# Compares of the edge pass as scalar_tensor_tensor with a tile of ones in a fused two-part GNN kernel

## The chip, the cores and the metric

The kernel runs on one core of a Trainium2 chip, as one launch. The metric is the device time of that core in microseconds (us), the median of several executions.

## The reference

A graph of 3750 nodes with 256 features and 63,750 edges (src, dst, sorted by dst; self loops are among them), each edge with one of 8 relation types. Two blocks, each with a layer norm and a relu ahead of it and its result added to x:

```python
h = relu(layernorm(x))
# block 1: relational graph attention, 4 heads of 64
feat = einsum('ni,rhid->rnhd', h, conv_weights)          # 8 relations
el, er = (feat[type, src] * attn_l[type]).sum(-1), (feat[type, dst] * attn_r[type]).sum(-1)
alpha = softmax of leaky_relu(el + er, 0.2) over the edges of each dst
x = x + segment_sum(alpha * feat[type, src], dst) + h_bias
h = relu(layernorm(x))
# block 2: three layers of mean aggregation, then a linear layer
h = h @ W_in + b_in
for l in range(3):
    agg = segment_sum(h[src], dst) / max(deg, 1)
    h = relu(agg @ W_agg[l] + h @ W_self[l] + b_hid[l])
x = x + h @ W_out + b_out
```

## The kernel before, in words

The work runs in five parts on the five engines of one core: PE (matmuls), DVE (vector), ACT (activations), POOL (GpSimd, here the gathers) and SP (DMA queue).

1. Setup (to about 150 us, with part 2): the edge lists are loaded, codes and positions of the edges are worked out, masks are stored.
2. Layer norm of x and transposes.
3. Feature stage (about 150 to 590 us): per block of 128 nodes, PE computes the features of all relations, ACT evicts them and stores them to `feat_tab` in DRAM.
4. **Edge pass** (about 595 to 1450 us): 42 steps of 12 tiles of 128 edges each (`SUBS = 42`, `U = 12`). Per step POOL gathers 12 tiles of rows from `feat_tab` by the indices in `fidx_i` (L1077, an indirect DMA each) into a ring of three groups; DVE adds the scores (`score`, L1405, which waits for the gathered rows), scans for the maxima (`scan`, `carry`, `shift`), ACT takes the exponentials, DVE and ACT scale the rows, PE sums them with one-hot matrices (`onehots`, L1456, made by DVE). After every fifth or sixth step the results of a chunk of 512 nodes are finished (`part`, L1504 to L1515 on DVE).
5. Aggregation (from about 1450 us to the end): three layers that multiply with the count table as a dense matrix, bound by PE.

The **count table** `a_tab` holds, for each pair of nodes, how many edges join them. It is made in windows of 16 of its rows (128 partitions: 16 rows times 8 blocks of 512 columns), while parts 3 and 4 run: 151 windows (`W1`) in the feature stage, 2 (`W2`) per step in the edge pass, 235 that matter in all. A window takes 4 tiles of edges (`DEPTH = 4`). For each tile `window_dve` (L226) makes two one-hot matrices in f16: `code` (L233, 128 columns, compared with `rel`) and `other` (L234, 512 columns, compared with `col_t`). Each compare is one DVE instruction with a scalar per partition. `window_pe` (L244) multiplies the two, `window_act` (L252) evicts the sum, `window_sp` (L260) stores it. `window_dve` waits for `rel` and for free slots of its ring of 8.

The order of a step on DVE is written out by hand in `step` (L1468): score of the next step, the last one-hots of this one, scan, turned one-hot (L1381), `shift_codes` for both windows (L223), carry, one-hots, shift, one-hots, then the first window (L1490), `scale` (L1465), the second window (L1493) and `select` (L1386, L1390, L1394). POOL's only wait per quarter of a group is for PE's sum of the group three steps back (L1086). All engines wait at the head of the block for `s_in`, which counts the memsets at L1352 to L1357.

Of the kernel before, what the change touches and what calls it, by code (L numbers as in the profile page):

```python
# [25 lines left out]
F16 = mybir.dt.float16  # L26
I16 = mybir.dt.int16
I32 = mybir.dt.int32
ALU = mybir.AluOpType
# [3 lines left out]
P = 128  # L33
# [27 lines left out]
WK, CQ = 16, 512  # L61
# [35 lines left out]
def gnn_kernel(nc, x, src, dst, etype, conv_w, attn_l, attn_r, h_bias, w_in, b_in, w_agg, w_self,  # L97
               b_hid, w_out, b_out, out):
    ctx = ExitStack()
    with ctx:  # L100
# [5 lines left out]
        def sb(name, shape, dt=FP32):  # L106
            return gat.enter_context(nc.sbuf_tensor(name, shape, dt))
# [58 lines left out]
        code_t, col_t = sb("code_t", [P, T]), sb("col_t", [P, T])  # L166
# [5 lines left out]
        iota_w = sb("iota_w", [P, P])  # L172
        iota_p = sb("iota_p", [P, 1])
        iota_c = sb("iota_c", [P, CQ], F16)
        hb_b = sb("hb_b", [P, F])
        bin_c = sb("bin_c", [P, K2])
        bout_b = sb("bout_b", [P, F])
# [11 lines left out]
        rel = sb("rel", [P, 8, DEPTH])  # L189
# [3 lines left out]
        code = side[:, 0:512].bitcast(F16).rearrange("p (s n) -> p s n", s=RING)  # L193
        other = side[:, 512:2560].bitcast(F16).rearrange("p (s n) -> p s n", s=RING)
# [10 lines left out]
        def tile_starts(dve, first, many):  # L205


            if not starts_held:
                starts_held.extend(dve.alloc_register(f"tiles{k}") for k in range(max(BLOCK_W)))
            regs = starts_held[0:many]  # L210
            dve.load(regs, lo_i[0:1, bass.ds(first, many)])
            return [dve.snap(r, min_val=0, max_val=T - DEPTH) for r in regs]

        built = Build(*[nc.alloc_semaphore(a) for a in ("pair_free", "pair_ready", "window_evicted")])
# [3 lines left out]
        def shift_codes(dve, first, los):  # L218


            dve.wait_ge(built.pair, first * DEPTH + 1)
            for k, lo in enumerate(los):
                dve.tensor_scalar(rel[:, k, :], code_t[:, bass.ds(lo, DEPTH)], win_f[:, bass.ds(first + k, 1)], None,  # L223
                                  ALU.subtract).then_inc(s_rel, 1)

        def window_dve(dve, w, par, k, lo):  # L226


            dve.wait_ge(s_rel, w + 1)
            dve.wait_ge(built.free, w * DEPTH + DEPTH)  # L230
            for j in range(DEPTH):
                s = par * DEPTH + j
                dve.tensor_scalar(code[:, s, :], iota_c[:, 0:P], rel[:, k, j:j + 1], None, ALU.is_equal)  # L233
                dve.tensor_scalar(other[:, s, :], iota_c[:, :], col_t[:, bass.ds(lo + j, 1)], None, ALU.is_equal  # L234
                                  ).then_inc(built.pair, 1)

        def window_pe(pe, w, par, bank, evicted):

# [69 lines left out]
        with nc.Block() as block:  # L308
            @block.sync
            def _(sp):  # L310
                sp.wait_ge(s_pad, 4)
                for a, buf in zip((dst, dst, src, etype), raw):
                    sp.dma_start(buf[:, 0:3, :], a[0:3 * P * P].rearrange("(c p j) -> p c j", c=3, p=P)
                                 ).then_inc(s_rl, 16)
                    sp.dma_start(buf[0:whole, 3, :], a[3 * P * P:E - rest].rearrange("(p j) -> p j", j=P)
                                 ).then_inc(s_rl, 16)
                    sp.dma_start(buf[whole:whole + 1, 3, 0:rest],
                                 a[E - rest:E].rearrange("(o j) -> o j", o=1)).then_inc(s_rl, 16)
# [378 lines left out]
        hi, lo, many, upto, none, over = [stg[0:1, 5200 + 256 * i:5200 + 256 * i + NTW] for i in range(6)]  # L697
# [346 lines left out]
        def at(s):  # L1044

            return s // G, s % G
# [22 lines left out]
        with nc.Block() as block:  # L1069
# [33 lines left out]

            @block.scalar
            def _(act):
                act.wait_ge(s_in, 7)
                for slot in range(2):
                    act.sem_inc(s_stored[slot], 16)
                w = 0
# [102 lines left out]

            @block.tensor
            def _(pe):
                pe.wait_ge(s_in, 7)
                w = 0
                for b in range(NBLK):
                    for cc in range(4):
# [132 lines left out]
            def _(dve):  # L1351
# [3 lines left out]
                dve.memset(a_row[:, :], -BIG).then_inc(s_in, 1)  # L1355
                dve.memset(d_row[:, :], -BIG).then_inc(s_in, 1)
                dve.memset(fac[:, :], 1.0).then_inc(s_in, 1)  # L1357
                dve.wait_ge(s_in, 6)
                dve.sem_inc(built.free, RING)
                dve.sem_inc(built.pair, 1)  # L1360
                dve.sem_inc(built.evicted, 2)
# [5 lines left out]
                w = 0  # L1367
                for b in range(NBLK):
                    many = BLOCK_W[b]
                    los = tile_starts(dve, w, many)  # L1370
                    shift_codes(dve, w, los)
                    for k in range(many):
                        window_dve(dve, w + k, (w + k) % 2, k, los[k])
                    w += many

                tiles_of = lambda i, j, q, n: bass.ds(num(i, j, U, q * QT), n)
# [91 lines left out]
                def step(i, j, last=False):  # L1468
                    nxt, then = after(i, j, 1), after(i, j, 2)
                    if not isinstance(i, int):  # L1470
                        dve.tensor_copy(dcol[:, j:j + 1], dsel[:, bass.ds(num(i, j, 1, 0), 1)]).then_inc(s_dc, 1)
                    if not last:
                        score(*nxt)
                    onehots(i, j, NQT - 1)
                    if not last:
                        scan(*nxt)
                    if inside(*then):
                        make_turned(*then)
                    w = window_no(i, j, 0)
                    los = tile_starts(dve, w, W2)  # L1480
                    shift_codes(dve, w, los)
                    if not last:
                        carry(*nxt)
                        onehots(*nxt, 0)
                        shift(*nxt, now=(i, j))
                        onehots(*nxt, 1)
                    else:
                        dve.wait_ge(s_cd, num(*nxt, 1, 1))
                        bring(i, j)
                    window_dve(dve, w, window_pair(i, j, 0)[0], 0, los[0])  # L1490
                    if not last:
                        scale(*nxt)
                    window_dve(dve, window_no(i, j, 1), window_pair(i, j, 1)[0], 1, los[1])  # L1493
                    if inside(*then):
                        select(*then)
# [35 lines left out]

            @block.sync
            def _(sp):
                sp.wait_ge(s_in, 7)
                sp.dma_start(h_tab.rearrange("(b p) f -> p b f", p=P), outs[:, 0:1, :].to_broadcast([P, NP // P, RW])
                             ).then_inc(s_hz, 16)
                sp.dma_start(a_tab[NREAL * P:NTW * P, :].rearrange("(w p) c -> p w c", p=P),
# [90 lines left out]
                with when(sp, 3):  # L1628
                    load_dst(*at(2))
                    for s in range(SUBS):  # L1630
                        i, j = at(s)
# [419 lines left out]
```

## Time and profile before

| | us |
|---|---|
| median of 3 runs | 2551.33 (2548.22 to 2555.97) |
| the profiled execution, its own time | 2551.76 |
| its span, first to last instruction | 2549.9 |

| engine | busy us | share of the span |
|---|---|---|
| PE | 2109.2 | 83% |
| DVE | 1399.5 | 55% |
| ACT | 709.9 | 28% |
| POOL | 681.9 | 27% |

Busy time is the time in which an engine has an instruction under way that counts as work. The share is a mean over stages of quite different make: POOL is busy in the setup and in the edge pass alone, the last 1050 us are nearly all PE. For a change in the edge pass the rows of that stretch are to be read. In the rows "issue" is idle time in which the engine waited for nothing that the profile shows. On DVE an instruction's reported end lies up to 0.1 us behind the start of the next, so the time it takes away from the engine is read from start to start.

### The profile page before, as it was taken

What the parts mean: (1) busy time and instruction counts of PE and PEld (TensorE: products, weight loads), DVE (VectorE), ACT (ScalarE), POOL (GpSimd) and SP (SyncE); (2) the same over time, 40 slices, a digit from 0 to 9 for tenths busy, and PEclk for the clock granted to TensorE, in tenths of its full rate; (3) what the DMA queues carried; (4) which work ended last, traced back from release to release, by engine and by line L of the source; (5) the groups of instructions that cost most, each with busy time, mean ns of one, the idle gap of its engine ahead of it and who ended that gap; (6) DMA issues with size and microseconds to landing.
All of it is one profiled execution on the core that took longest, in us unless ns stands there. A gap on an engine that the chain in (4) does not pass through costs nothing. (4 is left out here: it accounts for less than half of the span.)

```text
span 2549.9 us, 30015 instructions
## 1 busy us (share of the span) xinstructions
PE 2109.2 (83%) x9258; PEld 1140.3 (45%) x9259; DVE 1399.5 (55%) x3828; ACT 709.9 (28%) x2133; POOL 681.9 (27%) x549
## 2 busy tenths in 40 slices
PE   2257878784887878887888659999989999999999
PEld 1233333333544555555555324444544444544445
DVE  5756666663768787878877458888721011100001
ACT  0223433332445465555555320000001000000000
POOL 3200000005888887878886000000000000000000
PEclk9689999996777898878988879999999999999999
DMA  5043333335445554555545142223132222333332
GB/s 147 19 152 119 121 119 120 121 121 161 131 125 147 141 164 137 160 138 160 162 132 132 63 134 82 80 81 90 53 94 88 86 90 83 91 100 112 112 103 79
DMA packets 249426, 290.29 MB, mean 114 GB/s; under 512 B 53217, under 2 KB 212134, under 8 KB 248998
## 3 DMA queue, kind: packets, MB, share of 16 engines
q1 hardware_dynamic: 195166, 181.12, 23.5%
q0 software_dynamic: 24192, 67.12, 10.0%
q10 hardware_dynamic: 29896, 39.99, 4.4%
q8 instruction: 78, 1.28, 0.2%
q14 instruction: 94, 0.77, 0.1%
HBM read 201.20 MB, written 86.96 MB: 113 GB/s over the span
## 5 line engine op out<-in xcount | busy, mean ns | idle before, releaser
L1917 PE MATMUL PS<-a_sb,y_sb 128*128 128x512 f16 (+2 forms) x4320 | 874.4, 363 | 44.0 <-DVE y_sb L1993 31.4
L1077 POOL DMA_INDIRECT work<-feat_tab,fidx_i x504 | 641.0, 1272 | 652.1 <-issue 647.7
L1917 PEld LDWEIGHTS PS<-a_sb,y_sb 128*128 128x128 bf16 (+1 forms) x4320 | 407.9, 98 | 510.1 <-issue 70.0
L244 PE MATMUL PS<-side 128*128 128x512 f16 x940 | 271.6, 415 | 133.9 <-ACT side L252 121.9
L1139 ACT ACTIVATE work<-work 128x64 f32<-128x64 f32 x1344 | 332.6, 335 | 0.0
L234 DVE TENSOR_SCALAR side<-iota_c,col_t 128x512 f16<-128x512 f16 x940 | 325.2, 346 | 0.0
L233 DVE TENSOR_SCALAR side<-iota_c,rel 128x128 f16<-128x128 f16 x940 | 232.5, 247 | 135.8 <-PE PS L244 135.8
L1286 PE MATMUL PS<-work,stg 128*128 128x260 f32 x1008 | 304.4, 454 | 1.8 <-ACT work L1139 1.8
L2007 DVE TENSOR_TENSOR mean<-PS,rdeg 128x1024 f32<-128x1024 f32 (+1 forms) x24 | 27.2, 1135 | 416.0 <-PE PS L1917 415.7
L1859 ACT ACTIVATE hT<-mean,bh_c 128x512 f32<-128x512 f32 (+1 forms) x48 | 30.3, 678 | 789.4 <-DVE mean L2011 789.4
L1286 PEld LDWEIGHTS PS<-work,stg 128*128 128x128 f32 x1008 | 216.0, 226 | 61.1 <-issue 16.4
L244 PEld LDWEIGHTS PS<-side 128*128 128x128 f16 x940 | 89.6, 107 | 319.8 <-ACT side L252 203.1
L1226 PE MATMUL PS<-wbuf,hT 128*128 128x512 f32 x480 | 226.8, 595 | 0.0
L252 ACT ACTIVATE side<-PS 128x512 f16<-128x512 f32 x235 | 136.2, 593 | 124.2 <-PE PS L244 99.5
L1970 DVE TENSOR_REDUCE dpart<-a_sb 128x512 f32<-128x2560 f16 (+1 forms) x40 | 167.1, 4177 | 1.0
L1236 PE MATMUL PS<-er_win,stg 128*128 128x32 f32 x1008 | 132.0, 291 | 20.9 <-DVE stg L1381 20.9
L1236 PEld LDWEIGHTS PS<-er_win,stg 128*128 128x128 f32 x1008 | 126.9, 207 | 24.0 <-DVE stg L1381 21.8
L1116 ACT ACTIVATE stg<-PS 128x512 f32<-128x512 f32 x120 | 71.6, 597 | 225.1 <-PE PS L1226 225.1
L1226 PEld LDWEIGHTS PS<-wbuf,hT 128*128 128x128 f32 x480 | 92.0, 192 | 75.4 <-issue 58.2
L1244 PE MATMUL PS<-ident,sc 128*48 128x128 f32 x42 | 14.9, 355 | 98.6 <-DVE sc L1407 98.6
L2017 DVE TENSOR_TENSOR left<-PS,y_sb 128x1024 f32<-128x1024 f32 (+1 forms) x16 | 18.5, 1158 | 140.7 <-ACT y_sb L1864 140.7
L1456 DVE TENSOR_TENSOR stg<-iota_w,dstloc 128x512 f32<-128x512 f32 x126 | 86.0, 683 | 1.4
(243 smaller groups left out, 1562.5 us busy)
## 6 DMA issues: line engine op xcount, KB each, us to landing
a_sb<-a_tab SPq DMA_DIRECT2D x126, 640.0 KB, 4.4
feat_tab<-stg ACTq DMA_DIRECT2D x120, 260.0 KB, 2.1
a_tab<-side SPq DMA_DIRECT2D x235, 128.0 KB, 1.7
stg<-dst_tab SPq DMA_DIRECT2D x42, 384.0 KB, 3.8
work<-feat_tab,fidx_i POOLq DMA_INDIRECT x504, 3.1
h_tab<-outs SPq DMA_DIRECT2D x42, 130.0 KB, 2.2
h_tab<-outs SPq DMA_DIRECT2D x1, 4160.0 KB, 15.8
stg<-h_tab SPq DMA_DIRECT2D x8, 520.0 KB, 5.0
```

The costliest lines, as they stand in the source:

```text
L233: dve.tensor_scalar(code[:, s, :], iota_c[:, 0:P], rel[:, k, j:j + 1], None, ALU.is_equal)
L234: dve.tensor_scalar(other[:, s, :], iota_c[:, :], col_t[:, bass.ds(lo + j, 1)], None, ALU.is_equal).then_inc(built.pair, 1)
L244: pe.matmul(PS[:, bank, :], code[:, s, :], other[:, s, :], start=(j == 0), stop=(j == DEPTH - 1)).then_inc(built.free, 1)
L252: act.activation(counts[:, par, :], PS[:, bank, :], ACT.Copy).then_inc(built.evicted, 1)
L1077: pool.indirect_dma_start(out=ring[:, s, 0:FE], out_offset=None, in_=feat_tab[:, :], in_offset=bass.IndirectOffsetOnAxis(ap=idx, axis=0)). ...
L1139: ins = act.activation(a, a, ACT.Copy, scale=ring[:, s, F + h:F + h + 1])
L1226: mm = pe.matmul(PS[:, cc, :], hT[:, k, b * P:(b + 1) * P], wc[:, k, cc * 512:(cc + 1) * 512], start=(k == 0), stop=(k == K2 - 1))
L1236: mm = pe.matmul(PS[:, ERB, u * RH:(u + 1) * RH], onehotT[:, u * P:(u + 1) * P], er_win[:, :], start=True, stop=True)
L1286: mm = pe.matmul(PS[:, OUTS[j], 0:EXT], onehot[:, t, :], ring[:, j * U + t, 0:EXT], start=(t == 0), stop=(t == U - 1), skip_group_check=True)
L1456: dve.tensor_tensor(onehot[:, q * QT:(q + 1) * QT, :], iota_w[:, :].unsqueeze(1).to_broadcast([P, QT, P]), dstloc[:, tiles_of(i, j, q, QT) ...
L1917: mm = pe.matmul(SUMS(ug, n)[:, f, :], y_sb[l % 2][0:rows_of, kb, s, f * P:(f + 1) * P], a_sb[0:rows_of, load % SLOTS, kb % KB, 0:n], star ...
L1970: dve.tensor_reduce(to[:, 0:n], a_sb[:, load % SLOTS, :, 0:n].rearrange("p k c -> p c k"), AX.X, ALU.add).then_inc(s_dp, 1)
```

## The change

In the edge pass the two compares of a pair are made by `scalar_tensor_tensor`: (iota is_equal scalar) times a tile of ones, `one_h`, a new f16 tile of 128x512, set once by a memset at the head of the block. The result is the same 0 or 1. In the feature stage `window_dve` is called with `fast=True` and keeps `tensor_scalar`. The memset adds one to the count `s_in` that all engines wait for.

```diff
+        one_h = sb("one_h", [P, CQ], F16)
...
-        def window_dve(dve, w, par, k, lo):
+        def window_dve(dve, w, par, k, lo, fast=False):
...
             for j in range(DEPTH):
                 s = par * DEPTH + j
-                dve.tensor_scalar(code[:, s, :], iota_c[:, 0:P], rel[:, k, j:j + 1], None, ALU.is_equal)
-                dve.tensor_scalar(other[:, s, :], iota_c[:, :], col_t[:, bass.ds(lo + j, 1)], None, ALU.is_equal
-                                  ).then_inc(built.pair, 1)
+                if fast:
+                    dve.tensor_scalar(code[:, s, :], iota_c[:, 0:P], rel[:, k, j:j + 1], None, ALU.is_equal)
+                    dve.tensor_scalar(other[:, s, :], iota_c[:, :], col_t[:, bass.ds(lo + j, 1)], None, ALU.is_equal
+                                      ).then_inc(built.pair, 1)
+                else:
+                    dve.scalar_tensor_tensor(code[:, s, :], iota_c[:, 0:P], rel[:, k, j:j + 1], one_h[:, 0:P],
+                                             ALU.is_equal, ALU.mult)
+                    dve.scalar_tensor_tensor(other[:, s, :], iota_c[:, :], col_t[:, bass.ds(lo + j, 1)], one_h[:, :],
+                                             ALU.is_equal, ALU.mult).then_inc(built.pair, 1)
...
@@ block.scalar, block.tensor, block.sync
-                act.wait_ge(s_in, 7)
+                act.wait_ge(s_in, 8)
...
@@ block.vector
+                dve.memset(one_h[:, :], 1.0).then_inc(s_in, 1)
-                dve.wait_ge(s_in, 6)
+                dve.wait_ge(s_in, 7)
...
@@ feature stage
-                        window_dve(dve, w + k, (w + k) % 2, k, los[k])
+                        window_dve(dve, w + k, (w + k) % 2, k, los[k], fast=True)
```

The calls in `step` (L1490, L1493) stay as they are and so take the new branch.

## Rows read from the trace of the kernel before

**Rows 1.** Windows: busy us of each engine (x instructions), granted clock, DMA; edge pass.

```profile
595.00:1392.00 797.00, 633.31 (x2854) 413.60 (x2854) 611.41 (x1942) 414.86 (x1546) 641.04 (x504) 0.82 0.53 147
```

**Rows 2.** POOL's gathers, L1077: least/median/longest ns, first and last start; idle before.

```profile
L1077 POOL DMA_INDIRECT work<-feat_tab,fidx_i x504: 942/946/3402, 595.2 to 1390.8; - x168
...
  issue: 647.7, 497
  PE PS L1286: 4.4, 7
```

**Rows 3.** Timeline of DVE: start us, duration us; the step before.

```profile
914.42 0.24 DVE L233 TENSOR_SCALAR side<-iota_c,rel 128x128 f16<-128x128 f16 x1
```

**Rows 4.** Timeline of DVE, 928.7 to 934: both windows of a step.

```profile
928.73 0.24 DVE L233 TENSOR_SCALAR side<-iota_c,rel 128x128 f16<-128x128 f16 x1
928.89 0.34 DVE L234 TENSOR_SCALAR side<-iota_c,col_t 128x512 f16<-128x512 f16 x1
...
930.43 1.21 DVE L1465 TENSOR_TENSOR work<-work 128x1024 f32<-128x1024 f32 x1
931.56 0.24 DVE L233 TENSOR_SCALAR side<-iota_c,rel 128x128 f16<-128x128 f16 x1
...
933.26 0.25 DVE L1386 TENSOR_TENSOR tmask<-typ_t,iota_w 128x96 f32<-128x96 f16 x1
933.54 0.56 DVE L1390 TENSOR_TENSOR tsel<-PS,tmask 128x384 f32<-128x384 f32 x1
```

**Rows 5.** Timeline of POOL, the same stretch.

```profile
929.04 1.59 POOL L1077 DMA_INDIRECT work<-feat_tab,fidx_i  x1 [0.30 <-issue]
930.93 3.40 POOL L1077 DMA_INDIRECT work<-feat_tab,fidx_i  x1 [0.30 <-issue]
934.64 0.95 POOL L1077 DMA_INDIRECT work<-feat_tab,fidx_i  x1 [0.30 <-issue]
```

**Rows 6.** DVE's first instruction of a step that reads gathered rows, L1405; its idle time.

```profile
L1405 DVE TENSOR_TENSOR sc<-work,er_sel x42: 223/244/269, 623.8 to 1395.9; 128x48 f32<-128x48 f32 x42
...
  DMA work<-feat_tab,fidx_i: 67.8, 21
```

**Rows 7.** Groups by form, DVE: count | busy us, mean ns | idle before.

```profile
L234 DVE TENSOR_SCALAR side<-iota_c,col_t 128x512 f16<-128x512 f16 x940 | 325.2, 346 | 0.0
L233 DVE TENSOR_SCALAR side<-iota_c,rel 128x128 f16<-128x128 f16 x940 | 232.5, 247 | 135.8 <-PE PS L244 135.8
L1450 DVE SCALAR_TENSOR_TENSOR top<-mk,cd,top 48x128 f32<-48x128 f32 x42 | 14.4, 344 | 1.5
L609 DVE SCALAR_TENSOR_TENSOR hT<-hT 128x512 f32<-128x512 f32 x1 | 0.7, 693 | 4.7 <-PEq L377 4.7
L223 DVE TENSOR_SCALAR rel<-code_t,win_f 128x4 f32 x235 | 38.2, 224 | 16.9 <-DVE side L234 7.9 <-issue 6.9 <-DVE top L1417 0.8
L1504 DVE TENSOR_SCALAR rden<-stg 128x16 f32<-128x16 f32 x8 | 1.3, 165 | 0.0
L1352 DVE MEMSET outs<- 128x780 f32 x1 | 0.7, 708 | 5.5 <-PEq L130 5.5
```

**Rows 8.** Timeline of DVE at the start of the pass.

```profile
629.39 0.68 DVE L1456 TENSOR_TENSOR stg<-iota_w,dstloc 128x512 f32<-128x512 f32 x1
629.99 1.21 DVE L1465 TENSOR_TENSOR work<-work 128x1024 f32<-128x1024 f32 x1
631.12 0.23 DVE L1405 TENSOR_TENSOR sc<-work,er_sel 128x48 f32<-128x48 f32 x1
```

**Rows 9.** Timeline of POOL, the same stretch.

```profile
629.86 2.33 POOL L1077 DMA_INDIRECT work<-feat_tab,fidx_i  x1 [0.30 <-issue]
```

**Rows 10.** Timeline of DVE: the work of a chunk, its first row and the row behind it.

```profile
991.04 0.16 DVE L1504 TENSOR_SCALAR rden<-stg 128x16 f32<-128x16 f32 x1
...
1000.51 0.23 DVE L1405 TENSOR_TENSOR sc<-work,er_sel 128x48 f32<-128x48 f32 x1
```

More of the change, by code:

```diff
@@ L1214, in _ @@
             def _(pe):
-                pe.wait_ge(s_in, 7)
+                pe.wait_ge(s_in, 8)
                 w = 0
@@ L1533, in _ @@
             def _(sp):
-                sp.wait_ge(s_in, 7)
+                sp.wait_ge(s_in, 8)
                 sp.dma_start(h_tab.rearrange("(b p) f -> p b f", p=P), outs[:, 0:1, :].to_broadcast([P, NP // P, RW])
```

## The prediction

> **What bounds the kernel now.** I read the window table of the edge pass first, then POOL's gathers as a group, then one step of the pass in the timelines of DVE and POOL. In the window table of 595 to 1392 us the reader is to see that no engine is full by its busy time: PE 633 of 797 us, DVE 611, POOL 641 [rows 1]. The group of the gathers says what the busy time hides. There are 504 of them, from 595.2 to 1390.8 us. Before nearly every one (497) POOL is idle for "issue", which is its own overhead and no wait, and only 4.4 us in all went to waiting for PE [rows 2]. 641 us over 504 is 1.27 us each; the pass of 797 us over 504 is 1.58, so 0.30 to 0.31 us lie between two. **POOL is the bound of the edge pass**: 12 gathers of 1.58 us are 18.97 us per step, and 42 steps are 797 us. DVE needs less: the step whose first window build begins at 914.42 and ends at the next one at 928.73 takes 14.31 us without a wait of DVE [rows 3, 4]. The other steps end in DVE's wait for the gathered rows, 67.8 us in 21 waits at L1405 [rows 6].
>
> A gather alone takes 942 to 946 ns (least and median), so 0.95 + 0.30 = 1.25 us, 15.0 us per step. The other 3.9 us per step are delay. The timelines show of what. In the step at 928.73 the compares of the first window (L233, L234, back to back) run 1.70 us, then L1465 1.13 us, then the second window's, then L1386 without a gap, and only before L1390 (933.54, after L1386's end at 933.51) DVE has a small gap [rows 4]. The gather that starts at 929.04 takes 1.59 us and the one at 930.93 takes 3.40: it ends at 934.33, 0.82 us after L1386 ended; the next takes 0.95 again [rows 5]. So a gather that meets this chain is held by it until DVE has a gap, and the two together lose 0.64 + 2.45 = 3.1 us of the 3.9. One gather gets through in the first window, one waits out the rest.
>
> **The change part by part.** The feature stage keeps tensor_scalar (`fast=True`), so its 151 windows cost what they did. In the edge pass 42 x 2 windows x 4 pairs = 336 pairs of compares become scalar_tensor_tensor (STT below). No instruction is moved; one memset is added, and the count that the engines wait for at the block's head is one higher.
>
> *The memset of `one_h`* (128x512) stands ahead of the whole stage: a memset of 780 columns took 708 ns [rows 7], so 512 are at most that and, in proportion, 0.5 us. All engines wait for it: **+0.5 us**.
>
> *The price of an STT.* A pair now occupies DVE for 1.70 / 4 = 0.425 us (starts at 928.73, 928.89, and the end of the run at 930.43 [rows 4]); the rows' own means, 247 and 346 ns [rows 7], are 0.08 us longer each, since the next one starts before the end of the last. An STT of 128 columns with a pointer scalar took 344 ns, one of 512 with a plain number 693 ns (both f32); a pointer adds 224 - 165 = 59 ns (L223 against L1504), so 512 with a pointer is 752 [rows 7]. All of these are f32. No row shows an STT on f16, so the price has two ends. If f16 gains nothing, a pair is 0.344 + 0.752 - 0.16 = 0.94 us, **+0.51**. If it runs two columns where f32 runs one, the column part ((752 - 344) / 384 = 1.06 ns) halves: 276 + 480 - 160 = 0.60 us, +0.17. A gain would need an STT under the tensor_scalar's own 4-columns-at-a-time form (0.26 ns a column: 99 ns more for 384 more columns [rows 7]), and no row with two tensors comes near that, so nothing lies below the lower end but a rival of 3 in 100 (E). I take the upper end: the rows that are STT are the nearest to the operation. Per step that is 8 x 0.51 = **+4.1 us on DVE**.
>
> The Trainium skill (Vector Engine (DVE) Microarchitecture Reference, section 5.1, Performance modes) lists the operations for which the faster modes are enabled as copy, cast, tensor_scalar and tensor_tensor; STT is not among them, so by it the upper end holds. No row of this trace has STT on f16.
>
> *What it does to the gathers.* DVE itself has room: 14.31 + 4.1 = 18.4 us is still below POOL's 18.97. The question is what POOL does meanwhile. An STT with `one_h` reads two tensors from SBUF, as L1456, L1465, L1405 and L1386 do. The start of the pass has such a chain without one compare in it: L1456, L1465 and L1405 follow each other without a gap from 629.39 to 631.35, and the gather that starts at 629.86 takes 2.33 us and ends at 632.19, 0.84 after that chain's end [rows 8, 9]. It was not let in at either seam. So two-tensor operations hold a gather off as the compares do, and a chain of them until its first gap. After the change the chain window, L1465, window, L1386 is 4.78 + 2 x 4 x 0.51 = 8.9 us in place of 4.78 (928.73 to 933.51). I take it that as many gathers get through in it as now: one. Then POOL's step becomes longer by just what the chain becomes longer, **42 x 4.1 = +172 us**; DVE, at 18.4 of the new 23.1 us, waits for gathers at L1405 in most steps. Nothing covers this, since POOL has no other slack. ACT, PE and the table's stores have longer to do the same work and cost nothing; if POOL's delay went away, DVE would be next.
>
> The last stage (from about 1450 us) and the feature stage don't change. **Sum**: 172 + 0.5 = +172.5 us on the profiled execution's 2551.76 us, which stands 0.4 us from the median of the runs (2551.33): **2724 us**, +6.8%.
>
> **The rivals.**
>
> *A, the port is free.* STT lets gathers through, between or under its instructions. Then a gather costs 1.25 us and POOL's step falls to some 16 us, and DVE bounds the pass. From the first L1405 to the last are 772.1 us for 41 steps [rows 6], with six times the work of a chunk, 9.5 us on DVE (991.04 to 1000.51 [rows 10]). DVE's floor is 41 x 18.4 + 57 = 811 us, +39, and +4.1 for the step behind the last: **2595 us**. Between this and the forecast every further gather that slips through a step's chain takes 42 x 1.25 = 52 us off. For it: one gather gets in between compares already [rows 5]. Against it: rows 8 and 9. The Trainium skill (SBUF — State Buffer, Who interferes with whom) has a rule on this side: outside the two-port modes a DVE instruction with two SBUF inputs takes only the read interface that it shares with GpSimd, while writing DMA descriptors needs the write interface (marked as inferred there), so by it tensor_scalar would block the gathers and STT would not. The gather at 629.86 disagrees.
>
> *B, nothing gets through.* Longer instructions leave no opening, and the gather of the first window waits too. That is 1.25 us per step more, +52: **2777 us**.
>
> *C, faster.* The STT on f16 does two columns at a time and the port is free. DVE's step is 14.31 + 8 x 0.17 = 15.7, its floor 41 x 15.7 + 57 = 701 us, 71 less than 772; POOL at about 16 us x 42 = 672 is under it. **2483 us**. The mechanism decides at the point where DVE's floor is what the pass takes now: (772 - 57) / 41 - 14.31 = 3.1 us a step, a pair of 0.82 us. Above that no freedom of POOL can make it faster. It needs both of my choices to be wrong.
>
> *D*, f16 at two columns with gathers held as now: 42 x 1.4 = +57, **2609 us**.
>
> *E*, the STT takes the compares' fast form and costs the same: 2552 us. Nothing in the rows has an STT near that.
>
> **How the numbers follow.** Forecast 0.46; A, with the cases between it and the forecast, 0.29; B 0.08; C 0.08; D 0.06; E 0.03. About 0.3% is what a measurement of this kernel can tell from no change, 8 us. All but C and E are above it: slower 0.88, with 0.09 for faster and 0.03 for the same. The range goes from A's floor to B, 2590 to 2785 us, and leaves out C and E.
>
> **What would show it.** In the profile after, the two compares as SCALAR_TENSOR_TENSOR of about 344 and 750 ns, each window build 3.7 us long; the chain to L1390 without a gap, 8.9 us; a gather of 6 to 8 us in each step, ending 0.8 us after L1386; POOL's mean at about 1.6 us with hardly a wait for PE; steps of 23 us with DVE waiting at L1405. POOL waiting for PE in most steps, steps of 18.4 us and gathers under 1.3 us on average would be A; compares of 276 and 480 ns would be C or D. Feature-stage windows that change would make the reading of the diff wrong.

## The result, and the profile after

The changed kernel takes **2794.7 us** (median of 8 runs, 2785.2 to 2797.8) against 2550.9 us (8 runs of the kernel before beside it): ratio 1.095, 95% interval 1.094 to 1.097, or **244 us slower**. The forecast was 2724 us, with a range to 2785. The sign was right, and it is the wait of the gathers that pays for the change; how many gathers share that wait was wrong, and the time lies above the range.

The window table of the edge pass after, from the first gather's start to the last one's end (columns as in [rows 1]):

```profile
598.00:1629.00 1031.00, 715.39 (x2854) 438.62 (x2854) 769.96 (x1942) 421.85 (x1562) 877.35 (x504) 0.69 0.40 114
```

The pass takes 1031 us where it took 797 [rows 1]: 234 of the 244 us. The same count of matmuls (2854) and gathers (504) is spread over more time. PE's busy time grows as well, by 82 us at a granted clock of 0.69 where it was 0.82, but POOL hardly waits for PE (the row below), so that is not what sets the length of the pass. DVE's busy time grows by 159 us, POOL's by 236, and POOL's is what the pass has grown by. The gathers as a group, least, median and longest in ns, and the first read of gathered rows on DVE, which is L1413 now (lines behind the change have moved by 7 or 8):

```profile
L1084 POOL DMA_INDIRECT work<-feat_tab,fidx_i x504: 942/946/10328, 598.3 to 1627.9; - x168
...
  issue: 649.7, 493
  PE PS L1293: 3.4, 11
...
  DVE sc L1413: 130.2, 27
```

Least and median are what they were [rows 2], the longest is 10.3 us where it was 3.4. POOL still waits for nobody (3.4 us), and DVE waits for it twice as long (130.2 us against 67.8 [rows 6]). A step of the timeline of DVE (start us, duration us), with both windows:

```profile
1063.24 0.34 DVE L239 SCALAR_TENSOR_TENSOR side<-iota_c,rel,one_h 128x128 f16<-128x128 f16 x1
1063.50 0.73 DVE L241 SCALAR_TENSOR_TENSOR side<-iota_c,col_t,one_h 128x512 f16<-128x512 f16 x1
...
1066.94 1.21 DVE L1473 TENSOR_TENSOR work<-work 128x1024 f32<-128x1024 f32 x1
1068.08 0.34 DVE L239 SCALAR_TENSOR_TENSOR side<-iota_c,rel,one_h 128x128 f16<-128x128 f16 x1
...
1071.78 0.24 DVE L1394 TENSOR_TENSOR tmask<-typ_t,iota_w 128x96 f32<-128x96 f16 x1
1072.05 0.56 DVE L1398 TENSOR_TENSOR tsel<-PS,tmask 128x384 f32<-128x384 f32 x1
```

and POOL in the same stretch:

```profile
1061.99 0.95 POOL L1084 DMA_INDIRECT work<-feat_tab,fidx_i  x1 [0.30 <-issue]
1063.24 9.60 POOL L1084 DMA_INDIRECT work<-feat_tab,fidx_i  x1 [0.30 <-PE PS L1293]
1073.14 0.95 POOL L1084 DMA_INDIRECT work<-feat_tab,fidx_i  x1 [0.30 <-issue]
```

A window takes 3.70 us (1063.24 to 1066.94; 1.70 before [rows 4]), the chain from the first compare to the end of L1394 8.78 us (4.78 before). The reader is to see the one gather of 9.60 us: it starts with the chain and ends at 1072.84, 0.82 us after L1394's end, the same 0.82 us as before [rows 4, 5]. But where two gathers shared the chain before, only this one is in it. 40 of the 504 gathers take over 9 us, one in nearly every step.

The rest of the 244 us: from the last gather's start to the end of the span it is 1167.1 us where it was 1159.1, 8 us more, which is the last two steps' compares at 4 us each, now with no gather left. The first gather starts 3.1 us later (598.3 against 595.2), but in the experiments that start lies anywhere from 595.7 to 600.2, with and without `one_h`, so the price of its memset can't be read from it.

### The profile page after: what moved, and what is told of

Same layout as the page of the kernel before. It is cut to its first block and busy times, and to the rows that moved or that the text cites. A ratio compares the mean times of both kernels' runs of the same rounds, so it can differ in the third digit from the quotient of the medians.

```text
span 2795.0 us, 30016 instructions
## 1 busy us (share of the span) xinstructions
PE 2200.7 (79%) x9258; PEld 1170.2 (42%) x9259; DVE 1566.9 (56%) x3829; ACT 713.3 (26%) x2133; POOL 918.1 (33%) x549
## 5 line engine op out<-in xcount | busy, mean ns | idle before, releaser
L1084 POOL DMA_INDIRECT work<-feat_tab,fidx_i x504 | 877.4, 1741 | 653.0 <-issue 649.7
L251 PE MATMUL PS<-side 128*128 128x512 f16 x940 | 320.3, 445 | 192.0 <-ACT side L259 106.7
L1293 PE MATMUL PS<-work,stg 128*128 128x260 f32 x1008 | 327.2, 481 | 1.8 <-ACT work L1146 1.1
L1293 PEld LDWEIGHTS PS<-work,stg 128*128 128x128 f32 x1008 | 231.5, 242 | 67.1 <-issue 15.9
L241 DVE SCALAR_TENSOR_TENSOR side<-iota_c,col_t,one_h 128x512 f16<-128x512 f16 x336 | 247.3, 736 | 0.0
L235 DVE TENSOR_SCALAR side<-iota_c,rel 128x128 f16<-128x128 f16 x604 | 151.6, 251 | 135.5 <-PE PS L251 135.5
L236 DVE TENSOR_SCALAR side<-iota_c,col_t 128x512 f16<-128x512 f16 x604 | 210.5, 349 | 0.0
L1138 ACT ACTIVATE work<-PS 128x48 f32<-128x48 f32 x42 | 8.9, 211 | 407.6 <-PE PS L1268 407.5
```

The source lines that it names most:

```text
L241: dve.scalar_tensor_tensor(other[:, s, :], iota_c[:, :], col_t[:, bass.ds(lo + j, 1)], one_h[:, :], ALU.is_equal, ALU.mult).then_inc(built ...
L251: pe.matmul(PS[:, bank, :], code[:, s, :], other[:, s, :], start=(j == 0), stop=(j == DEPTH - 1)).then_inc(built.free, 1)
L1084: pool.indirect_dma_start(out=ring[:, s, 0:FE], out_offset=None, in_=feat_tab[:, :], in_offset=bass.IndirectOffsetOnAxis(ap=idx, axis=0)). ...
L1293: mm = pe.matmul(PS[:, OUTS[j], 0:EXT], onehot[:, t, :], ring[:, j * U + t, 0:EXT], start=(t == 0), stop=(t == U - 1), skip_group_check=True)
```

## The experiments

Each was timed beside the kernel before on the same chip; the ratio is to that. "Excess" is what the 504 gathers took above 0.945 us each, "wait" what POOL waited for PE (busy time and idle row of the group of gathers). The kernel before has 165 us of excess and 4 of wait, the changed one 401 and 3.

| run | compares in the edge pass | us | ratio, 95% | excess | wait |
|---|---|---|---|---|---|
| e1 | tensor_scalar, wait per pair | 2531.4 | 0.991 (0.990 to 0.993) | 72 | 70 |
| e2 | STT, wait per pair | 2703.1 | 1.058 (1.056 to 1.060) | 79 | 220 |
| e3 | small one STT | 2631.2 | 1.031 (1.029 to 1.033) | 246 | 2 |
| e4 | STT, memset per pair | 2675.0 | 1.047 (1.046 to 1.049) | 193 | 91 |
| e5 | tensor_scalar, memset per pair | 2486.1 | 0.975 (0.972 to 0.977) | 92 | 19 |
| e6 | tensor_scalar, fixed columns | 2553.0 | 1.000 (0.999 to 1.001) | 167 | 4 |
| e7 | STT, one memset per step | 2755.2 | 1.080 (1.078 to 1.081) | 349 | 13 |
| e8 | tensor_scalar, small one 512 wide | 2632.2 | 1.033 (1.031 to 1.035) | 241 | 5 |
| e9 | large one STT | 2704.4 | 1.060 (1.059 to 1.062) | 305 | 4 |
| e10 | STT, short tensor_tensor per pair | 2815.4 | 1.103 (1.101 to 1.106) | 418 | 3 |
| e11 | STT, 6 semaphore increments per pair | 2777.1 | 1.088 (1.086 to 1.090) | 378 | 2 |
| e12 | tensor_scalar, memset per compare | 2483.8 | 0.974 (0.972 to 0.977) | 47 | 49 |
| e13 | tensor_scalar, 3 increments per pair | 2543.5 | 0.995 (0.993 to 0.997) | 158 | 2 |
| e14 | STT, 16 increments per pair | 2896.5 | 1.133 (1.131 to 1.135) | 68 | 403 |

### e1 and e2: a wait behind each pair

```diff
# behind the compare of 512 columns, edge pass only
+                    dve.wait_ge(built.pair, w * DEPTH + (j + 2))
```

> The kernel before, with one thing more: in the edge pass DVE waits for its own semaphore after each pair of compares, so that it has a short gap after each pair (the compares stay tensor_scalar). Gap theory (a gather is held off by DVE instructions of the holding kind only as long as they follow each other without a gap): a gather gets in at the next gap, at most 0.5 us away. The chain of two windows grows by 8 x 0.12 = 1.0 us to 5.8, but four to five gathers pass in it where it was one and a bit; POOL's step falls from 18.97 to about 17.4 us, the pass by 66 us: 2485 us, between 2465 (DVE's floor) and 2510. Rival (a gap this short, with the next holder right behind it, is no opening; what lets a gather in is something else): POOL's step grows by the 1.0 us of the chain, +42 us: 2593 us, gathers of 3.4 us and more stay.

> The changed kernel with the same wait after each pair of scalar_tensor_tensor. Gap theory: the gathers of 9.6 us vanish, none waits longer than a pair (1 us) or L1465's place (1.2 us); DVE becomes the bound with 14.3 + 8 x 0.62 = 19.3 us a step, 41 x 19.3 + 57 = 848 us for the pass from the first score to the last, +76 on before: 2630 us, between 2610 and 2660. Rival (two-tensor instructions on 16-bit data keep POOL off by what they are, gap or none): each step grows by another 1.0 us, 2795 + 40 = 2835 us.

In both the long gathers are gone (median 948 and 947 ns, and excess of 72 and 79 us), so **a gap of DVE is an opening, for STT as for tensor_scalar**. Both rivals fall. Both sizes missed on the same side, 46 and 73 us: POOL is no longer the bound (it waits 70 and 220 us for PE), and my floor for DVE left out that DVE itself waits for PE in its chain, such as 1.36 us ahead of the copy of the ends (into `a_row`) and 1.11 us ahead of `bring` in one step of e1. From the first score of the pass to the last these waits are 63 us in e1 and 67 in e2, and the kernel before has 64 us of them too. With them the floors (41 steps, and 57 us for the chunks) come to 746 and 915 us, where 750 and 909 were measured.

### e3 and e9: one part of the change alone

```diff
# e3: the compare of 512 columns stays; e9: the compare of 128 columns stays
-                    dve.scalar_tensor_tensor(..., one_h[...], ALU.is_equal, ALU.mult)
+                    dve.tensor_scalar(..., None, ALU.is_equal)
```

> Only the compare of 128 columns as scalar_tensor_tensor, the one of 512 stays tensor_scalar: the chain of a step grows by 8 x 0.09 = 0.8 us instead of 4. Length theory (one gather gets through the first window as in the kernel before, and only the chain's length counts): POOL's step 18.97 + 0.8, +32 us: 2583 us. Rival (the one gather that gets in between two tensor_scalar in the kernel before finds no opening once scalar_tensor_tensor stand among them): one gather waits the whole chain of 5.6 us, step 15.0 + 0.9 + 5.4 = 21.3 us, +100 us: 2650 us, with one gather of about 6.4 us in each step and none of 3.4.

> Only the compare of 512 columns as scalar_tensor_tensor, the one of 128 stays tensor_scalar: the other part of the change alone. A pair is 0.16 + 0.66 = 0.82 us, the chain of a step 4.8 + 8 x 0.40 = 7.9 us. If again no gather gets through, step 15.0 + 0.9 + 7.8 = 23.7 us, 2551 + 42 x 4.7 = 2750 us, with one gather of 8.8 us per step. Rival (the small tensor_scalar leaves the opening of the kernel before): 2698 us, one gather less delayed.

e3 went by its rival, 2631 us for 2650: the small compare grew by 0.10 us only, and the gather that got in is held as well. POOL in e3, one step:

```profile
1001.65 6.50 POOL L1084 DMA_INDIRECT work<-feat_tab,fidx_i  x1 [0.30 <-PE PS L1293]
```

So a third of the slowdown comes with an operation that costs DVE 34 us over the pass (336 x 0.10). e9 went by its rival too, 2704 us for 2698. The head of one chain of e9, DVE and then POOL:

```profile
892.61 0.24 DVE L239 TENSOR_SCALAR side<-iota_c,rel 128x128 f16<-128x128 f16 x1
892.77 0.73 DVE L240 SCALAR_TENSOR_TENSOR side<-iota_c,col_t,one_h 128x512 f16<-128x512 f16 x1
893.44 0.24 DVE L239 TENSOR_SCALAR side<-iota_c,rel 128x128 f16<-128x128 f16 x1
```

```profile
892.65 1.67 POOL L1083 DMA_INDIRECT work<-feat_tab,fidx_i  x1 [0.30 <-PE PS L1292]
894.63 6.78 POOL L1083 DMA_INDIRECT work<-feat_tab,fidx_i  x1 [0.30 <-issue]
```

One gather ends at 894.32, 0.88 us behind the start of the second small compare (893.44), though nothing but compares runs there, and the next one waits to the end of the chain. It is so in 25 of the steps; in 13 others a gather gets in at the head of the chain and the next one waits 7.6 us. The two parts alone, +78 and +154 us, add up to 232 of the 244: nearly the whole.

### e8: what closes the opening of the kernel before

```diff
+        code_w = sb("code_w", [P, RING, CQ], F16)
...
-                dve.tensor_scalar(code[:, s, :], iota_c[:, 0:P], rel[:, k, j:j + 1], None, ALU.is_equal)
+                dve.tensor_scalar(code_w[:, s, :], iota_c[:, :], rel[:, k, j:j + 1], None, ALU.is_equal)
```

> The kernel before with tensor_scalar throughout, but in the edge pass the compare of 128 columns is made 512 wide (into a tile of its own, of which PE reads the first 128), so that a pair takes 0.52 us from start to start instead of 0.425, the same as in e3, without a two-tensor instruction. Rate theory (the opening in the first window is there only at the shorter rate; what closed it in e3 was the 0.1 us per pair): one gather of 6.5 us per step as in e3, 2631 us. Kind theory (it is scalar_tensor_tensor that closes it, tensor_scalar of any length leaves it): one gather gets through, only the chain is 0.8 us longer, +34 us, 2586 us, gathers of about 1.9 and 3.9 us.

2632.2 us, within 1 us of e3, and the same long gather. DVE's row and POOL's of one step:

```profile
895.76 0.34 DVE L235 TENSOR_SCALAR code_w<-iota_c,rel 128x512 f16<-128x512 f16 x1
896.03 0.34 DVE L238 TENSOR_SCALAR side<-iota_c,col_t 128x512 f16<-128x512 f16 x1
...
901.10 0.24 DVE L1390 TENSOR_TENSOR tmask<-typ_t,iota_w 128x96 f32<-128x96 f16 x1
```

```profile
895.68 6.48 POOL L1081 DMA_INDIRECT work<-feat_tab,fidx_i  x1 [0.31 <-issue]
```

**There is no two-tensor instruction among these compares.** What e3 and e8 share is a compare of 128 columns that takes 0.26 us from start to start where it took 0.16, and that closes the opening, whatever the kind of the compare. The kind theory falls: here an STT and a tensor_scalar of the same length are alike for a gather. But the rate theory fails too as I put it, by the pair: in e9 a pair takes 0.83 us, twice what it takes in the kernel before, and the opening is still there, with the small compare at 0.16 us.

### e4, e5, e7, e10, e12: a short instruction in the chain

```diff
# e4 (changed kernel), e5 (kernel before): behind each pair; e7: once per step, ahead of L1465; e12: behind each compare; n: a new column each time
+                        dve.memset(nop_c[:, n:n + 1], 0.0)
# e10 (changed kernel): behind each pair
+                        dve.tensor_tensor(nop_c[:, n:n + 1], iota_w[:, 0:1], ones[:, 0:1], ALU.mult)
```

> The changed kernel with a memset of one column (nothing reads it) after each pair in the edge pass, and no wait. Theory of kinds (the memset reads nothing and is no holder, so at the seam before it a waiting gather gets in, without any gap): as with the gaps, no gather above 2 us; DVE is the bound with 18.3 + 8 x 0.08 = 19.0 us a step: 2615 us, between 2600 and 2650. Rival (only an idle DVE lets a gather in, and a queue of DVE instructions of any kind holds it): the chain grows by 0.6 us, 2795 + 27 = 2822 us, gathers of about 10 us.

> The kernel before (tensor_scalar), with the one-column memset after each pair of compares in the edge pass. If what e4 showed holds for any chain (a memset is an opening for POOL and takes no time from DVE), gathers of 3.4 us vanish as in e1, but without the 0.12 us that the wait costs each pair: DVE's step stays at 14.3 us, POOL's falls to 16.7 us (e1's excess of 72 us over the pass), the pass from 797 to about 730 us: 2485 us, between 2470 and 2515. Rival (at the compares' short rate the sequencer can't issue the memsets in time, so they cost what e1's waits cost): 2530 us.

> The changed kernel with a single memset of one column per step, behind the last compare of the first window, ahead of L1465. Count theory (each opening in the chain lets one gather through, and each gather let through takes its 1.25 us off POOL's step): 42 x 1.25 = 52 us less than the changed kernel, 2742 us; in place of one gather of 9.6 us one of about 4.5 and one of about 5.5. Rival (what counts is the length of the longest stretch without an opening, 5.1 us in place of 8.8): step 15.0 + 0.9 + 5.0 = 20.9 us, 2795 - 42 x 3.6 = 2644 us.

> The changed kernel with a tensor_tensor of one column, both inputs in SBUF (nothing reads its result), after each pair in the edge pass: as short as e4's memset, but of the kind that holds gathers off. Short theory (an opening is there behind any instruction that is shorter than the time the sequencer needs to issue the next one, so that DVE catches up with its queue; the kind doesn't matter): gathers get through as in e4, none above 3 us, 2675 us plus up to 30 us for the 8 short instructions: 2675 to 2710 us. Kind theory (the memset was an opening because it reads nothing): none gets through, the chain grows by 0.6 us: 2820 us.

> e5 with the one-column memset behind every compare, not only behind every pair. If openings are what the pass still lacks, POOL's excess falls from 93 us toward 60 (what the other holders, L1456, L1465 and L1381, cost), 20 us less than e5: 2465 us. Rival (what is left of the delays is at L1465 and L1381, and DVE loses more to gathers in its way): 2486 us, as e5.

e4, DVE and then POOL:

```profile
1013.39 0.74 DVE L242 SCALAR_TENSOR_TENSOR side<-iota_c,col_t,one_h 128x512 f16<-128x512 f16 x1
1014.06 0.34 DVE L240 SCALAR_TENSOR_TENSOR side<-iota_c,rel,one_h 128x128 f16<-128x128 f16 x1
1014.08 0.06 DVE L245 MEMSET nop_c<- 128x1 f32 x1
1014.33 0.74 DVE L242 SCALAR_TENSOR_TENSOR side<-iota_c,col_t,one_h 128x512 f16<-128x512 f16 x1
```

```profile
1012.84 2.19 POOL L1087 DMA_INDIRECT work<-feat_tab,fidx_i  x1 [0.30 <-issue]
1015.33 1.57 POOL L1087 DMA_INDIRECT work<-feat_tab,fidx_i  x1 [0.30 <-issue]
1017.21 1.76 POOL L1087 DMA_INDIRECT work<-feat_tab,fidx_i  x1 [0.30 <-issue]
```

The memset moves next to nothing on DVE: from L242 to L240 it is 0.67 us with it and 0.66 to 0.67 without, and a window takes 3.74 us for 3.70. Yet the gather that waited ends at 1015.03, 0.89 us behind the memset's end. Four gathers pass where one did, and 120 us of the 244 are gone; the miss of 60 us against the expectation has the same cause as in e2 (DVE waits 84 us for PE from the first score to the last). e10's tensor_tensor is short as well, but reads two tensors from SBUF:

```profile
1021.80 0.14 DVE L245 TENSOR_TENSOR nop_c<-iota_w,ones 128x1 f32<-128x1 f32 x1
1021.87 0.33 DVE L240 SCALAR_TENSOR_TENSOR side<-iota_c,rel,one_h 128x128 f16<-128x128 f16 x1
```

```profile
1021.16 9.87 POOL L1088 DMA_INDIRECT work<-feat_tab,fidx_i  x1 [0.30 <-issue]
```

No gather gets in there, and the time is that of the kind theory, 2815 for 2820. So **a one-column memset is an opening, and a one-column tensor_tensor with both inputs in SBUF is none**. An instruction need not be free of SBUF to be one. In the kernel before, L1412 follows L1456 without a gap and reads one tensor from SBUF and one from PSUM:

```profile
921.20 0.68 DVE L1456 TENSOR_TENSOR stg<-iota_w,dstloc 128x512 f32<-128x512 f32 x1
921.80 0.40 DVE L1412 TENSOR_TENSOR_SCAN fw<-mk,PS 48x128 f32<-48x128 f32 x1
```

```profile
921.58 1.12 POOL L1077 DMA_INDIRECT work<-feat_tab,fidx_i  x1 [0.30 <-issue]
```

The gather that meets L1456 ends at 922.70, 0.90 us behind the start of L1412, and so does each of the 21 gathers that start while L1456 runs and L1412 follows it without a gap (0.89 to 0.91 us). The seam from L1381 to L223, a tensor_scalar of four f32 columns, lets them in in the same way (34 gathers, 0.88 to 0.92 us behind the start of L223).

e7 counts the openings: one opening per step takes 40 us off the changed kernel (52 expected by count, 151 by the longest stretch), 2755 us for 2742; its rows show a gather of about 6 us and one of about 3.5 in place of one of 9.6.

In the kernel before the same memset gives **2486 us, 2.5% less than the kernel before and 11% less than the changed one**, as expected (2485). Its pass takes 737 us. Here the memset is not quite free: a window takes 1.80 us for 1.70, which is 8 us over the 84 windows. DVE and POOL, one step of e5:

```profile
924.26 0.06 DVE L238 MEMSET nop_c<- 128x1 f32 x1
924.41 0.40 DVE L235 TENSOR_SCALAR side<-iota_c,col_t 128x512 f16<-128x512 f16 x1
```

```profile
923.71 1.00 POOL L1080 DMA_INDIRECT work<-feat_tab,fidx_i  x1 [0.30 <-issue]
925.02 2.38 POOL L1080 DMA_INDIRECT work<-feat_tab,fidx_i  x1 [0.31 <-issue]
927.70 1.06 POOL L1080 DMA_INDIRECT work<-feat_tab,fidx_i  x1 [0.30 <-issue]
```

e12 shows where this ends: twice the memsets halve the excess again (92 to 47 us), but POOL then waits 49 us for PE, and the time stays at e5's, as its rival had it.

### e6, e11, e13, e14: is it the issue of instructions?

```diff
# e6 (kernel before): no register instruction between the compares
-                dve.tensor_scalar(other[:, s, :], iota_c[:, :], col_t[:, bass.ds(lo + j, 1)], None, ALU.is_equal)
+                dve.tensor_scalar(other[:, s, :], iota_c[:, :], col_t[:, j:j + 1], None, ALU.is_equal)
# e13 (kernel before, 3), e11 (changed kernel, 6), e14 (changed kernel, 16): ahead of each pair
+                    for _ in range(3):
+                        dve.sem_inc(passed, 1)
```

> The kernel before, but in the edge pass the compare of 512 columns takes its scalar from the fixed columns 0 to 3 of col_t in place of the window's own, so that the sequencer has no register instruction between the compares (the count table of the edge pass's windows is then of the wrong edges; the work is the same). Issue theory (the one opening in the first window of the kernel before is there because DVE takes its instructions as fast as the sequencer issues them; with longer compares the sequencer is ahead and the opening is gone): without the register instructions the opening goes too. One gather then waits the whole chain of 4.8 us: gathers of 5.6 us, POOL's step 15.0 + 0.9 + 4.65 = 20.6 us, +67 us: 2618 us. Rival (the opening belongs to tensor_scalar or to its rate, not to the issue): 2551 us, gathers of 1.6 and 3.4 us as before.

> The changed kernel with six semaphore increments (of a semaphore that no one waits for here) ahead of each compare of 128 columns in the edge pass: no DVE work, only a slower issue of the next instruction. Issue theory (a gather gets in wherever DVE has to take its next instruction fresh from the sequencer): openings at the compares, no gather above 5 us, and the pass falls toward e2's and e4's: 2675 to 2740 us. Rival (DVE's queue is fed long ahead, since L1456 and L1465 before the runs are long): 2795 us, one gather of 9.6 us.

> The kernel before (tensor_scalar) with three semaphore increments ahead of each pair of compares in the edge pass: no DVE work, a slower issue only. Issue theory (in the kernel before DVE catches up with its queue once in the first window, because a pair of 0.425 us is close to what the sequencer needs to issue it; that is the one opening): with a slower issue DVE catches up at nearly every pair, the gathers of 3.4 us go, 2490 to 2530 us. Rival (the opening has nothing to do with the issue): 2551 us, gathers of 1.6 and 3.4 us as before.

> The changed kernel with sixteen semaphore increments ahead of each compare of 128 columns, in place of e11's six. Issue theory: e11's six kept the issue just ahead of the pairs of 0.93 us in most steps; sixteen can't, so nearly every gather gets in, none stays at 9 us, and the time falls to what DVE then needs: 2680 to 2760 us. Rival: 2795 us, one gather of 9.6 us in each step.

e8 and e9 left open why the first window has an opening with the small compare at 0.16 us and none at 0.26. My theory was that DVE catches up with its sequencer there. Less to issue (e6) changed nothing; more to issue in the kernel before (e13) left the pattern of 1.8 and 3.39 us gathers and gave 14 us; six increments in the changed kernel (e11) let gathers in in a few steps, while 36 of them still have one of over 9 us. Sixteen (e14) are so many that DVE itself stands still, 0.65 us ahead of each pair ("issue" in its rows), and neither expectation holds: gathers are fast (excess 68 us), and DVE's gaps cost more than they bring. **The theory is not borne out, and why 0.10 us more on the small compare closes the opening stays open.**

## Why the prediction was wrong in its size

- *POOL is the bound of the edge pass, DVE second.* Right: pass and POOL's busy time grew alike (234 and 236 us), and e4, e5, e7 and e12, which sped the gathers up at little cost to DVE, all gained.
- *The price of an STT.* Right at the upper end: 336 and 736 ns for the 344 and 752 that I took, a pair 0.925 us for 0.94. f16 gains nothing, as the Trainium skill's list of operations with faster modes has it (Vector Engine (DVE) Microarchitecture Reference, section 5.1).
- *Two-tensor instructions hold a gather off like tensor_scalar, and a chain of them to its first gap.* Right in the holding, by the gather of 9.60 us and by e2 and e10. "To its first gap" is too narrow: a memset or L1412 ends the hold without a gap, and L1390, ahead of which I read the gap as the cause [rows 4], also takes one of its inputs from PSUM, so its rows can't tell the two apart. The gathers of 2.33 us [rows 9] and 9.60 us disagree with the Trainium skill's inference (SBUF — State Buffer, Who interferes with whom) that `tensor_tensor` takes only the read interface and so leaves descriptor generation alone. The page's other statement there, that a DVE instruction with two SBUF inputs contends with a GpSimd instruction that reads SBUF, fits, since the gather reads its indices from there; no run here separates its reads from its writes.
- ***"I take it that as many gathers get through in it as now: one." This is the step that failed.*** None gets through. That is 1.25 us per step, 42 x 1.25 = 52 us, and I had it as rival B with 8 in 100. I had rows for it: the chain at the start of the pass let nobody in at either seam [rows 8, 9], while the opening in the first window was seen only between compares at 0.16 and 0.26 us. I carried an opening over to a rhythm at which I hadn't seen it; e3 and e8 show that 0.10 us more on the small compare closes it, and e9 that 0.40 us more on the large one alone leaves one.
- *The sum.* Even with B it fell short, 2777 for 2795. The last two steps' compares stand behind the last gather and add 8 us in full, which I had counted for DVE's floor (in A) but not for POOL's sum. Another 0.2 us per step (24.5 us measured, 24.3 by B) is 9 us. The range ended 8 us above B's value, with no room for such terms.
- *Rivals A, C and D* needed the port free or f16 at two columns; neither is so. The floors of A and C also left out the 64 us in which DVE of the kernel before waits for PE from the first L1405 to the last, so their times are that much too low, and with them the lower end of the range. *The memset and its count* can't be seen.

## What to carry to other kernels

Where GpSimd issues gathers beside a busy DVE, look for the longest unbroken chain of DVE instructions of the kinds that held them off here (the fast tensor_scalar compares, and instructions with two tensors from SBUF): most gathers stand still in it, and a longer form of the same work makes the gather that meets it wait longer. Such a chain can be opened at little cost by one-column memsets between its members (here 66 us gained, 2.5%), better than by a wait (22 us). And an opening that a trace shows in one rhythm is no opening in another: bound it by none at all, at full weight.

## What the runs showed of the hardware that I had not expected

- A memset of one column takes hardly any time between two long DVE instructions (0.67 us from start to start with it, 0.66 to 0.67 without; 0.10 us per window of four short pairs in e5), and still lets a waiting gather in. A tensor_tensor of one column with two SBUF inputs costs 0.07 us and lets none in.
- An instruction with one tensor from SBUF and one from PSUM, right behind an instruction that holds the gathers, lets the waiting gather in as well: it ends 0.89 to 0.91 us behind that instruction's start (L1412, 21 gathers).
- Two compares at 0.26 us each (e8) keep POOL out of a chain of 5.6 us in most steps (33 gathers of 5 to 7 us), while at 0.16 and 0.26 us one gather gets in, in nearly every first window and at nearly the same place of it (it ends 1.90 us behind the first compare's start, 0.89 us behind that of the third large one). At 0.16 and 0.66 us (e9) one gets in too. No experiment explained the difference.
